# Stores inside the last stage, a shorter opening load, and a weight split moved into its consumer

**Profile.** How to read it: one execution, slowest core, us unless ns; L and a number is a source line. 1 busy time by engine, 2 the same in 40 slices (tenths; PEclk the granted TensorE clock), 3 DMA queues, 4 the chain that set the end, 5 groups by cost and what they waited for, 6 DMA issues and landing times. The chain is left out here.

```text
span 2977.0 us, 44702 instructions
## 1 busy us (share of the span) xinstructions
PE 2570.6 (86%) x12888; PEld 1658.9 (56%) x12888; DVE 2070.6 (70%) x4112; ACT 1462.4 (49%) x2742; POOL 773.9 (26%) x734
## 2 busy tenths in 40 slices
PE   6999988699999997799996999977777777699997
PEld 5888854244444443688885676643222222366665
DVE  5666668677777773466654767748888899767775
ACT  3333323266666665223323666645555555366664
POOL 1011010023333333100101122106566666512110
PEclk9999989599999998799997999988989999899999
DMA  4211225322322230221120111100000000011102
GB/s 155 68 56 54 65 89 189 80 70 70 72 73 72 72 73 24 87 68 60 50 68 28 46 46 57 57 11 1 1 0 0 0 0 1 0 57 58 56 30 85
DMA packets 128300, 160.07 MB, mean 54 GB/s; under 512 B 20672, under 2 KB 83072, under 8 KB 127824
## 3 DMA queue, kind: packets, MB, share of 16 engines
q1 hardware_dynamic: 128176, 158.60, 18.1%
HBM read 131.91 MB, written 26.25 MB: 53 GB/s over the span
## 5 line engine op out<-in xcount | busy, mean ns | idle before, releaser
L1676 DVE TENSOR_REDUCE a_max_of<-a_a 128x1 f32<-128x512 f32 (+3 forms) x608 | 382.9, 660 | 138.1 <-PE a_a L1756 80.8
L1604 ACT ACTIVATE a_probs<-a_b 128x512 f32<-128x512 f32 (+3 forms) x768 | 334.8, 498 | 147.2 <-PE a_b L1768 115.2
L759 DVE SCALAR_TENSOR_TENSOR a_hid<-a_u,a_gelu_b,a_gate_bc 128x512 f32<-128x512 f32 x320 | 236.5, 746 | 176.7 <-ACT a_u L934 154.3
L2115 POOL TENSOR_TENSOR a_hc<-a_h,a_c_bc 128x512 f32<-128x512 f32 x256 | 324.9, 1273 | 99.2 <-DVE a_h L2032 93.4
L374 ACT ACTIVATE a_silu<-a_x 128x512 f32<-128x512 f32 x160 | 95.6, 597 | 458.7 <-PE a_x L464 458.7
L934 ACT ACTIVATE a_u<-a_u,w_f_b 128x512 f32<-128x512 f32 x336 | 218.5, 656 | 189.3 <-PE a_u L1034 187.7
L2276 PE MATMUL a_y<-a_hc,w_ident 128*128 128x512 f32 x512 | 292.0, 675 | 11.4 <-POOL a_hc L2115 10.7
L233 DVE TENSOR_TENSOR a_prod<-a_silu,a_x 128x512 f32<-128x512 f32 x160 | 110.0, 687 | 234.1 <-PE a_x L470 232.6
L1752 PE MATMUL a_a<-a_k_stack,a_q_stack 96*128 96x512 bf16 (+3 forms) x768 | 237.2, 348 | 38.4 <-DVE a_k_stack L1723 23.5
L1768 PE MATMUL a_b<-a_q_stack,a_k_stack 99*128 99x512 bf16 (+3 forms) x768 | 199.5, 334 | 12.3 <-ACT a_probs L1604 7.3
L2176 ACT ACTIVATE a_c_bc<-a_c 128x512 f32<-128x512 f32 x128 | 76.3, 596 | 244.2 <-POOL a_hc L2115 173.0
(11 more groups left out here) (246 smaller groups left out, 6125.7 us busy)
## 6 DMA issues: line engine op xcount, KB each, us to landing
a_gate_bc<-gate_rows SPq DMA_DIRECT2D x288, 256.0 KB, 4.4
qk_parts<-a1i_parts SPq DMA_DIRECT2D x96, 128.0 KB
v_rows<-a1i_v_pad SPq DMA_DIRECT2D x8, 1024.0 KB, 5.6
a_v_group<-v_rows SPq DMA_DIRECT2D x16, 512.0 KB, 4.5
a_inv_wide<-den_rows SPq DMA_DIRECT2D x64, 128.0 KB, 2.6
a_q_stack<-qk_parts SPq DMA_DIRECT2D x32, 192.0 KB, 3.1
a_k_stack<-qk_parts SPq DMA_DIRECT2D x96, 64.0 KB, 3.0
a_k_stack<-qk_parts SPq DMA_DIRECT2D x32, 192.0 KB, 3.2
```

What stands on the lines that cost most here:

```text
L759: dve.scalar_tensor_tensor(out=out, in0=act_out, scalar=gelu_b1[:, u:u + 1], in1=gate_bc[:, e, :], op0=ALU.subtract, op1=ALU.mult).then_in ...
L1604: act.activation(probs[:, j % 2, h, lo:hi], b_ps[:, n % 3, lo % HALF:(hi - 1) % HALF + 1], ACT.Exp, scale=float(T) ** -0.5).then_inc(s_exp, 1)
L1676: dve.tensor_reduce(max_of[:, lo // HALF, heads[0]:heads[-1] + 1, i], a_ps[:, n % 2, 0:len(heads) * (hi - lo)].rearrange("p (h k) -> p h k ...
L2115: pool.tensor_tensor(hc[:, s % 4, :], h[:, s % 4, :], c_bc[:, (s // 2) % 2, :], ALU.mult).then_inc(s_hc, 1)
```

**Starting point.**

- median of 3 runs: 2972.79 us (2969.82 to 2977.51)
- profiled execution: 2978.72 us, span 2977.0 us
- busy share of the span: PE 86%, DVE 70%, ACT 49%, POOL 26%
- granted TensorE clock, mean: 0.937 of full speed
- opening loads: issue of the router weights, the last of the small inputs: 3.28 to 3.71 us
- opening loads: last issue (second chunk of x): 5.18 to 5.61 us
- GpSimd pass over x beside the 32-element subtraction of rows 2: 1613.72, for 2.34 us
- choice of experts in the first chunk: begins 24.70 us, VectorE idle 5.66 us before it

**Task.**

```python
x = x + 0.5 * moe(layernorm(x))        # 8 experts of 128, top 2, SiLU, and a shared one
x = x + attention(layernorm(x))        # 16 heads
x = x + 0.5 * moe(layernorm(x))        # same weights
x = x + 0.5 * gelu_moe(layernorm(x))   # 8 experts of 128 to 512, top 2, and a shared one
x = x + scan_mixer(layernorm(x))       # state-space scan, 16 states
x = x + 0.5 * gelu_moe(layernorm(x))   # same weights
# gelu_moe: h = x @ down_w + down_b; router: softmax, top 2
#   out = sum over experts of gate * (gelu(gelu(h * mask) @ w1 + b1) @ w2 + b2)
#   out = (out + 0.1 * shared(h)) @ up_w + up_b + gelu(x) @ core_w + core_b
```

**Patch.** The GELU stage takes two new arguments. With `store`, the queue stores a chunk's x within the stage: chunk c - 2 after the gate rows of chunk c, the last two at the end. With `raw`, it splits the weights itself: ScalarE after the bias constants, VectorE between the statistics of the first chunk and the choice of experts; the statistics of the second chunk come after the gates of the first. The block `split_weights` is removed. The opening block waits for one chunk of x and the small inputs alone; the first units of weights and the second chunk of x get semaphores of their own, and their split in the first stage comes after the transposed halves are kept (ScalarE) and after the choice (VectorE).

```diff
 def ffn_moe(...):
@@ VectorE, chunk
                             if x_rest and not (isinstance(c, int) and c + 1 < FIRST_CHUNKS):
                                 dve.wait_ge(*x_rest)
+                            elif x_second and c == 0:
+                                dve.wait_ge(*x_second)
@@ VectorE, beginning
             norm_apply(0)
+            choose(0)
             if raw:
                 weights_low(slice(0, FIRST_UNITS), 0)
-            choose(0)
             weigh(0)
@@ ScalarE, beginning
             act.sem_inc(s_silu, 2)
+            for k in range(KD):
+                keep_half(0, 0, k)
             if raw:
                 weights_high(slice(0, FIRST_UNITS), 0)
-            for k in range(KD):
-                keep_half(0, 0, k)
             tanhs(0)
-def ffn_gelu(nc, tag, x, w, const, gate_rows):
+def ffn_gelu(nc, tag, x, w, const, gate_rows, raw=(), store=None):
@@ VectorE
+            def norm(c):
+                for t in range(CT):
+                    norm_stats(c, t)
+                norm_gather(c)
...
             constants_of_biases()
-            for c in range(2):
-                for t in range(CT):
-                    norm_stats(c, t)
-                norm_gather(c)
+            norm(0)
+            for n, (whole, part, rest) in enumerate(raw):
+                dve.wait_ge(s_wh, n + 1)
+                dve.tensor_tensor(rest[:, :, :], whole[:, :, :], part[:, :, :].bitcast(F32), ALU.subtract).then_inc(s_wl, 1)
             choose(0)
             pick(0)
             hits(0)
             low_h(0, 0)
             weigh(0)
+            norm(1)
             constants()
@@ the queue
             for c in range(CHUNKS):
                 chunk(c)
+                if store and c >= 2:
+                    sp.wait_ge(s_add, c)
+                    store(sp, c - 2)
+            if store:
+                for c in range(CHUNKS - 2, CHUNKS):
+                    sp.wait_ge(s_add, c + 2)
+                    store(sp, c)
@@ ScalarE
             act.activation(gelu_b1_hi[:, :, :], gelu_b1_twice, ACT.Copy).then_inc(s_gb1, 1)
+            for whole, part, rest in raw:
+                act.activation(part[:, :, :], whole[:, :, :], ACT.Copy).then_inc(s_wh, 1)
             for k in range(KD):
                 keep_half(0, k)
@@ TensorE
             h_out(0)
+            if raw:
+                pe.wait_ge(s_wl, len(raw))
             constants()
-def split_weights(nc, raw_and_halves):
...
 def build(nc, ins, out, stages):
+        def store_x(sp, c):
+            sp.dma_start(o_tiles[:, c * CT:(c + 1) * CT, :], x[:, c * CT:(c + 1) * CT, :]).then_inc(s_out, 16)
...
                 for n in by_unit:
-                    sp.dma_start(raw0[n][:, 0:FIRST_UNITS], ins[n][:, 0:FIRST_UNITS]).then_inc(s_first, 16)
+                    sp.dma_start(raw0[n][:, 0:FIRST_UNITS], ins[n][:, 0:FIRST_UNITS]).then_inc(s_units, 16)
                 for c in range(1, FIRST_CHUNKS):
-                    load_x(sp, c, s_first)
-                sp.wait_ge(s_first, 16 * (FIRST_CHUNKS + len(first) + len(by_unit)))
+                    load_x(sp, c, s_second)
+                sp.wait_ge(s_first, 16 * (1 + len(first)))
...
-                split_weights(nc, [({**second, **raw1}[n], *halves[n]) for n in split])
-                to_split.close()
+                raw_halves = [({**second, **raw1}[n], *halves[n]) for n in split]
...
-                ffn_gelu(nc, f"a{n}", x, weights(const, "f1_"), const, gate_rows)
+                last = n == len(stages) - 1
+                ffn_gelu(nc, f"a{n}", x, weights(const, "f1_"), const, gate_rows, raw=() if last else raw_halves,
+                         store=store_x if last else None)
+                to_split.close()
@@ closing block
-                for c in range(CHUNKS):
-                    sp.dma_start(o_tiles[:, c * CT:(c + 1) * CT, :], x[:, c * CT:(c + 1) * CT, :]).then_inc(s_out, 16)
                 sp.wait_ge(s_out, 16 * CHUNKS)
```

More of the change, by code:

```diff
@@ L67, in three_parts, with ffn_moe @@
     return dve.tensor_copy(part3, rest2)
-def ffn_moe(nc, tag, x, w, const, gate_rows, before, during, done, x_rest=None, raw=None):
+def ffn_moe(nc, tag, x, w, const, gate_rows, before, during, done, x_rest=None, x_second=None, raw=None):
     with ExitStack() as ctx:
@@ L593, in ffn_gelu @@
         misc = psum("misc", [P, CH])
+        s_wh = sem("weights_high_ready")
+        s_wl = sem("weights_low_ready")
         once = sem("dve_once")
@@ L2368, in build @@
         s_first = ctx.enter_context(nc.semaphore("first_inputs_here"))
+        s_units = ctx.enter_context(nc.semaphore("first_units_here"))
+        s_second = ctx.enter_context(nc.semaphore("next_of_x_here"))
         s_x = ctx.enter_context(nc.semaphore("rest_of_x_here"))
@@ L2373, in build @@
         s_out = ctx.enter_context(nc.semaphore("outputs_there"))
+        o_tiles = out.rearrange("b (t p) d -> p (b t) d", p=P)
+        def store_x(sp, c):
+            sp.dma_start(o_tiles[:, c * CT:(c + 1) * CT, :], x[:, c * CT:(c + 1) * CT, :]).then_inc(s_out, 16)
         def load_x(sp, c, here):
@@ L2411, in build @@
                 ffn_moe(nc, f"a{n}", x, f0, const, gate_rows, load_units, load_beside, early_here, x_rest=(s_x, 16 * (CHUNKS - FIRST_CHUNKS)),
-                        raw=({n[3:]: t for n, t in raw0.items()}, (s_first, 1), (s_w, 16 * len(by_unit))))
+                        x_second=(s_second, 16 * (FIRST_CHUNKS - 1)),
+                        raw=({n[3:]: t for n, t in raw0.items()}, (s_units, 16 * len(by_unit)), (s_w, 16 * len(by_unit))))
                 to_split.close()
@@ L2450, in _ @@
             def _(sp):
-                o_tiles = out.rearrange("b (t p) d -> p (b t) d", p=P)
-                for c in range(CHUNKS):
-                    sp.dma_start(o_tiles[:, c * CT:(c + 1) * CT, :], x[:, c * CT:(c + 1) * CT, :]).then_inc(s_out, 16)
                 sp.wait_ge(s_out, 16 * CHUNKS)
```

**Forecast.** It took TensorE, busy 86% of the span, to bound the kernel overall, but serial chains to bound three borders. Gains of 9 (end), 7 (middle) and 1.5 us (start) sum to 17.5, so 2972.8 becomes 2955 us, range 2946 to 2965.

**Outcome.** About level: a run takes 0.43% less time than it did.

The changed kernel takes 2959.53 us (median of 7 runs, 2957.35 to 2966.89) where the kernel before takes 2972.79 us (7 runs, 2969.82 to 2977.94): 13.3 us less, ratio 0.9957, 95% interval 0.9947 to 0.9967. The forecast was 2955 us within 2946 to 2965.

A forecast was written before the change was run, and what follows sets the result against it.

The forecast's parts named there:

- End, forecast 9 us: Program end: seven of eight stores move inside the stage, one stays; the end comes at about 2968 instead of 2977.0.
- Middle, forecast 7 us: Border before the GELU stage: dropping the split block gains 9.2 us, normalized x some 4 late, 2 back; net 7.
- the collision of VectorE and GpSimd: GELU stage: VectorE's two subtractions (5.8 us) and GpSimd's passes over x hinder each other; normalized x some 4 us late.
- the 2 us expected back: GELU stage: 2 us regained, since the second chunk's normalization no longer collides with a 32-element subtraction that took 2.19 us.
- Start, forecast 1.5 us: Opening: VectorE starts 4 us earlier through shorter loads, less 2.6 us for subtractions before the gates; net about 1.5 us.
- the 4 us assumed: Opening: with a quarter of the bytes awaited, VectorE starts at 6 to 9 instead of 11.8, 4 us gained.
- The three subtractions between choice and gates: First stage: the first weights' subtractions, formerly in idle time, now stand between choice and gates, costing 2.6 us.
- The way to no gain that the prediction named: Stores share the gate rows' queue: eight chunks each wait 3 us, x delayed 5.8; about 26 lost against 20, 2979 us.

**Why the prediction was right in sum, and where its terms missed.**

The main cause of the 13.3 us is the end of the program. The stores alone, moved into the last stage, brought 10.65 us (2966.65 against 2977.30 us); in the traces the stretch from the last addition into x to the end of the span shrank from 15.1 to 3.4 us. The prediction of 2955 us, 17.5 us less, summed 9 us at the end, 7 at the border in the middle and 1.5 at the start. The time fell within its range partly by luck: the first term was too small and the second much too large, and the two errors cancel in part.

- **End, forecast 9 us: mechanism right, term too small.** The prediction let one store take 1.1 us to issue and 5.2 us to land, read from eight stores in a row. While those eight lay in a row the DMA engines were full, at 340 GB/s, and the 5.2 us are the landing of the last of them; alone, a store's issue took 0.37 us and the span ended 3.4 us after the last addition. The stores inside the stage cost nothing that shows: from its first hidden matmul to the last addition that stage took 354.7 us before, 355.9 with the stores alone, 351.2 with the whole change.
- **Middle, forecast 7 us (9.2 less 4, and 2 back): too large.** Dropping the split's block did bring the GELU stage forward by 9.2 us, and the collision of VectorE and GpSimd cost about what was forecast (4 us): the power took 3.58 instead of 1.01 us and the first pass over x 3.79 instead of 1.90, 4.5 us together. The step that failed is the 2 us expected back, because a small subtraction in the choice of experts would no longer collide with GpSimd. It didn't collide (0.19 us instead of 2.19), but it isn't on the path: the exponential after it waits until ScalarE has done the GELU of h, which waits for TensorE. Nor is the choice as a whole: before the change the gates were ready at 1624.3 us, and TensorE turned to them at 1627.1, behind 60 small matmuls with the bias constants. With the statistics moved alone, which is what frees that subtraction, the kernel took 2977.95 us against 2978.74, no difference. So the border is 4.7 us shorter in the trace (41.0 to 36.3 us from the last addition to the first hidden matmul). In time the split alone brought less: 1.4 us by the medians, with an interval that holds up to 3.3 us gained.
- **The collision is shown by taking it away.** With VectorE's two subtractions held back until the normalized x was made, GpSimd's operations went back to 1.01 and 1.90 us. What that is worth in time is less certain. The changed kernel with this wait took 2957.34 us against 2977.30 for the kernel before (ratio 0.9930, 0.9916 to 0.9943; without the wait, in another set of runs, 0.9957, 0.9947 to 0.9967). For the split alone the same wait brought the gain from 1.4 to 5.9 us, with intervals that overlap.
- **What the prediction left out of the middle:** the length of that border also hangs on TensorE's clock. The 60 small matmuls ahead of the first hidden matmul took 10.3 us when the granted clock was at 2.4 GHz for part of them, 13.4 us when it stayed at 1.2 GHz. Both lengths occurred with the split block kept (10.3 us in the kernel before, 13.4 us with the stores alone).
- **Start, forecast 1.5 us: right within what can be measured.** The first statistics came at 6.8 us instead of 11.8, earlier by more than the 4 us assumed. The three subtractions between choice and gates took 2.6 us of it, as forecast. A further 0.6 us went in the first chunk, where TensorE idles 4.3 us (3.8 before) for VectorE's split of the other seven units. The first chunk's addition into x came 1.8 us earlier. At the end of the first stage, the three traces with the shorter opening lie 1.7 us ahead of the five without on the mean, and none overlaps; the opening alone brought 2.2 us by the medians, within noise (ratio 0.9997, 0.9986 to 1.0008).

The three parts alone add up to 10.65 + 2.15 + 1.36 = 14.2 us, near the 13.3 us of the whole, though each has an interval of some us to either side. The way to no gain that the prediction named, gate rows held up by stores, did not occur: in the last stage they landed 5.4 us after their issue with the whole change and 5.1 with the stores alone, against 5.1 before (medians). That way's sum doesn't come out either: eight waits of 3 us and the full 5.8 us are 29.8 us, not 26, which against 20 gained makes 2982.6 us and not 2979.

What stays open: the border in the middle is 4.7 us shorter in one trace, but the split alone gained 1.4 us by the medians; that trace is of the fastest of its twelve executions. And in the single traces the added wait shortens the border by only 0.7 us, while the gain grew from 13.3 to 20.0 us. How often the 60 matmuls meet which clock was not measured, since each kernel left one trace; the spread of the stages that nobody touched (6 us in attention and in the scan) is of the same size.

The Trainium skill, on the page "SBUF — State Buffer", section "Who interferes with whom", states that a VectorE instruction with two inputs in SBUF contends with a GpSimd instruction that reads SBUF, and that the order of issue, not the shape of the operation, decides which of the two is blocked. The traces agree: the power, issued 0.24 us into the first subtraction, ended only after it (3.58 us instead of 1.01), and with the order reversed it was VectorE that waited (7.96 us for its two subtractions instead of 5.82, beside a pass of GpSimd of 2.35 us).

**What to carry to other kernels.**

A program's last store deserves a place inside the last stage: what is left at the end is then one transfer, here 3.4 us instead of 15.1. When work is moved into another engine's idle time, ask whom it runs beside: two subtractions of 2.9 us each in VectorE's idle time delayed GpSimd, on the path, by 4.5 us, and one wait that reversed the order gave GpSimd that time back. A single trace of a short border can mislead: here the clock alone moved its length by 3.1 us. Before booking a shortened instruction as a gain, follow it to the next instruction that needs it: here that one waited for another engine anyway.

**What the runs showed of the hardware that was not expected.**

The prediction looked for the collision in GpSimd's passes over x, but 2.6 of its 4.5 us fell on a tiny operation: a power of 4 elements per partition took 3.58 us on GpSimd instead of 1.01 when VectorE's 128x2688 subtraction (2.95 us) had begun just before it. And a serial border's length came in two values 3.1 us apart, by the granted clock under the same 60 small matmuls (10.3 and 13.4 us), in kernels whose instructions at that border are the same.
